# Another layout of the split Q and K in DRAM, with fewer loads and more stores

## What was changed

The DRAM tensor gets the shape (Q or K, part, row in the head pair, batch, head pair, token), so that the eight head pairs of one row and batch stand side by side, 4 KB. The 2048 tokens of one partition, which were one row of 4 KB, are now stored as one 512 B piece per batch at a distance: each part is stored by eight transfers in place of one. The loads of one batch are three for Q and three for K in each half of the partitions; a load of Q repeats its source `count` times with a stride of zero, and a load of K takes `count` parts at once. The arithmetic is the same.

```diff
@@ split_parts
                 for k, done in enumerate((hi, mid, lo)):
                     for n in range(2):
                         sp.wait_ge(done, n + 1)
-                        sp.dma_start(C.qk_parts[n, k, :, :], parts[:, n, k, :]).then_inc(stored, 16)
-                sp.wait_ge(stored, 96)
+                        for b in range(B):
+                            sp.dma_start(C.qk_parts[n, k, :, b, :, :].rearrange("r g t -> g r t"), parts[:, n, k, b * S:(b + 1) * S]).then_inc(stored, 16)
+                sp.wait_ge(stored, 96 * B)
@@ attend
-    LOADS = 4 * sum(n for _, n, _, _ in STACK) + (2 if A.key_mask is not None else 0)
+    LOADS = 4 * len(STACK) + (2 if A.key_mask is not None else 0)
@@ attend, load(n)
-                    parts = lambda w: C.qk_parts[w, :, :, n * S:(n + 1) * S].rearrange("k (g x d) t -> x k d g t", x=2, d=HD)
+                    piece = lambda w, x, k: C.qk_parts[w, k, HD * x:HD * (x + 1), n, :, :].rearrange("r g t -> r (g t)" if isinstance(k, int) else "k r g t -> k r (g t)")
+                    flat = lambda m: m.rearrange("r g t -> r (g t)")
...
                     for s0, count, qp, kp in STACK:
                         for x in range(2):
-                            for k in range(count):
-                                rows = slice(64 * x + HD * (s0 + k), 64 * x + HD * (s0 + k + 1))
-                                sp.dma_start(QS[rows, p, :, :], parts(0)[x][qp]).then_inc(stacked[p], 16)
-                                sp.dma_start(KS[rows, p, :, :], parts(1)[x][kp + k]).then_inc(stacked[p], 16)
+                            rows = slice(64 * x + HD * s0, 64 * x + HD * (s0 + count))
+                            sp.dma_start(flat(QS[rows, p, :, :]), piece(0, x, qp).unsqueeze(0).to_broadcast([count, HD, NG * S])).then_inc(stacked[p], 16)
+                            sp.dma_start(flat(KS[rows, p, :, :]), piece(1, x, slice(kp, kp + count))).then_inc(stacked[p], 16)
@@ program
-        C.qk_parts = nc.dram_tensor("qk_parts", (2, 3, P, TOK), BF16, kind="Internal").ap()
+        C.qk_parts = nc.dram_tensor("qk_parts", (2, 3, 2 * HD, B, NG, S), BF16, kind="Internal").ap()
```

## What the kernel has to compute

```python
q = q.reshape(B, S, n_head, D)      # n_head = 16, D = 8
scores = jnp.einsum('bqhd,bkhd->bhqk', q, k) * scale
p = jax.nn.softmax(jnp.where(mask, scores, -big), axis=-1)
y = jnp.einsum('bhqk,bkhd->bqhd', p, v)
x = x + y @ w_out
```

## The kernel as it stood

| | |
|---|---|
| time, median of 3 runs | 4289.13 us (4287.58 to 4300.45) |
| time of the profiled execution | 4307.23 us |
| its span | 4305.3 us |
| PE busy | 82% |
| DVE busy | 65% |
| ACT busy | 51% |
| POOL busy | 32% |
| DMA queue q1 | 132572 packets, 73.21 MB, 8.7% of 16 engines |
| `qk_parts<-parts` | 24 transfers of 512 KB, 2.6 us from issue to landing |
| `QS<-qk_parts` and `KS<-qk_parts` | 384 transfers of 32 KB each |
| `L1001 PE MATMUL psum<-KS,QS` idle before | 188.1 us, 94.2 of it for `KS<-qk_parts` |

### One profiled run, no edit

One profiled execution on the slowest core, in us unless ns is written; L12 is line 12 of the kernel. 1 busy time (PEld: TensorE's weight loads), 2 busy tenths in 40 slices (PEclk: granted clock), 3 DMA queues, 4 the chain that ended last, 5 costly groups with the idle time before them and its releaser, 6 DMA issues. The chain is left out here.

```text
span 4305.3 us, 70557 instructions
## 1 busy us (share of the span) xinstructions
PE 3508.9 (82%) x23314; PEld 2213.5 (51%) x23314; DVE 2785.1 (65%) x8756; ACT 2200.4 (51%) x5112; POOL 1365.9 (32%) x1044
## 2 busy tenths in 40 slices
PE   4834962586998899889989997999799967966888
PEld 3711331233776477557746774677477623433455
DVE  4665658565886688578848884877588645545533
ACT  1022421244886588568847873887488622323321
POOL 1210000003663466156606651664256300000000
PEclk6856975687998999999999998999899977976889
DMA  0004200321000000000010000000000004103100
GB/s 21 1 5 84 28 6 2 67 25 32 5 4 16 17 4 5 23 9 5 4 28 5 4 5 28 4 5 4 27 5 4 4 35 46 17 7 78 19 26 10
DMA packets 132936, 77.76 MB, mean 18 GB/s; under 512 B 56010, under 2 KB 124632, under 8 KB 132572
## 3 DMA queue, kind: packets, MB, share of 16 engines
q1 hardware_dynamic: 132572, 73.21, 8.7%
HBM read 52.35 MB, written 13.64 MB: 15 GB/s over the span
## 5 line engine op out<-in xcount | busy, mean ns | idle before, releaser
L1767 PE MATMUL psum<-Wqkv,xs 128*128 128x512 f32 x1152 | 629.7, 635 | 86.0 <-DVE xs L1882 54.0
L1990 POOL TENSOR_TENSOR t<-qk,TB 128x512 f32<-128x512 f32 x384 | 571.2, 1509 | 57.3 <-ACT sqk L2017 57.3
L1940 DVE CUSTOM_DVE_ANT_0 sml<-psum,win,nrq 128x160 f32<-128x160 f32 (+1 forms) x1536 | 471.6, 362 | 177.2 <-PE psum L1791 174.2
L2069 ACT ACTIVATE el<-sml,nml 128x160 f32<-128x160 f32 (+1 forms) x1536 | 510.0, 408 | 49.9 <-DVE nml L1940 48.3
L1995 POOL TENSOR_TENSOR t<-t,t 128x1024 f32<-128x1024 f32 x192 | 458.2, 2387 | 15.1
L1195 ACT ACTIVATE PT<-psum 128x1024 f32<-128x1024 f32 (+1 forms) x256 | 245.6, 969 | 404.3 <-PE psum L1038 221.1
L1998 POOL TENSOR_TENSOR t<-t,rt 128x512 f32<-128x512 f32 x192 | 204.0, 1063 | 654.7 <-DVE rt L1905 654.2
L1813 PEld LDWEIGHTS psum<-VV,pO 128*128 128x128 f32 x3072 | 379.2, 192 | 59.3 <-issue 37.3
L1813 PE MATMUL psum<-VV,pO 128*128 128x65 f32 x3072 | 389.1, 270 | 8.5 <-ACT pO L2084 6.1
L1001 PE MATMUL psum<-KS,QS 48*128 48x256 bf16 (+2 forms) x1024 | 195.9, 308 | 188.1 <-DMA KS<-qk_parts 94.2
L1791 PE MATMUL psum<-kTl,qTl 64*128 64x160 f32 (+1 forms) x3072 | 293.7, 310 | 0.0
(11 more groups left out here) (488 smaller groups left out, 6622.8 us busy)
## 6 DMA issues: line engine op xcount, KB each, us to landing
qk_parts<-parts SPq DMA_DIRECT2D x24, 512.0 KB, 2.6
QS<-qk_parts SPq DMA_DIRECT2D x384, 32.0 KB
KS<-qk_parts SPq DMA_DIRECT2D x384, 32.0 KB
Wqkv<-in_L_ffn_Wqkv_dram SPq DMA_DIRECT2D x18, 512.0 KB, 4.9
VP<-VV SPq DMA_DIRECT2D x192, 32.5 KB, 1.9
Wo<-in_L_ffn_Wo_dram SPq DMA_DIRECT2D x6, 512.0 KB, 6.1
mi<-in_mask_Bx1xSxS_ik_dram SPq DMA_DIRECT2D x1, 2048.0 KB, 8.7
WV<-in_L_ffn_expert_wv_dram SPq DMA_DIRECT2D x4, 512.0 KB
```

Of the source, the lines that this page charges most:

```text
L1767: nc.tensor.matmul(F[:, :], xs[:, u // 2 % 2, u % 2 * P:(u % 2 + 1) * P], Wqkv[:, w:w + CH], start=True, stop=True).then_inc(p_full, 1)
L1940: last = nc.vector.tensor_tensor_reduce(sm[:, c % 2, k, 0:W], SC[c % 2][:, hh, x * W:(x + 1) * W], win[:, u % 2, 0, KW - W:KW], nrq8[:, u ...
L1990: nc.gpsimd.tensor_tensor(t2[:, :, H, d * H2:(d + 1) * H2], qk[:, :, H, (1 - d) * H2:(2 - d) * H2], TB[:, u % 2, :, d * H2:(d + 1) * H2].u ...
L2069: last = nc.scalar.activation(e[:, c % 2, k, KW - W:KW], sm[:, c % 2, k, 0:W], ACT.Exp, scale=-1.0, bias=nm[:, c % 2, k:k + 1])
```

## Forecast, written ahead of the run

The prediction took waits for transfers, at split-stage ends (stores) and attention starts (loads), as the bound where the change acts. Stores +40 us and loads about -12 us summed to +28 us: 4317 us, range 4278 to 4375.

## Measured

New time over old: 1.0193, so slower.

The changed kernel takes 4373.46 us (median of 4 runs, 4367.83 to 4375.78), the kernel before took 4288.35 us beside it (4281.58 to 4300.45): ratio 1.0193, 95% interval 1.0168 to 1.0218. It is slower by 72 to 93 us. The direction is the one forecast; the size is three times the +28 us of the sum.

The account below looks back on a forecast made before the run.

Parts of the forecast that it names:

- the +28 us of the sum: Whole kernel: +40 us for stores in four split stages and about -12 us for loads, giving 4317 us.
- The stores become exposed and the kernel slower: End of each split stage: stores, hidden until now, end near 356.7 instead of 346.7, +10 us, four times; slower 0.68.
- One issue costs 0.35 us, so that 48 stores wait for the DMA engines and not for SyncE: Split stages: issue-bound only if transfers spread (48 x 0.35 us, +5 each); with eight engines, transfers take 22.3 us.
- Eight of the sixteen DMA engines carry the stores, at 29 ns per row of 512 B: Split-stage stores: eight outermost means eight engines, 16 x 29 ns = 0.46 us per store, 22.3 us for 48.
- The loads give back about 12 us: Attention starts: busiest engine's 68 rows at 163 ns take 11 us against 13.6, 2.6 us earlier four times, plus small waits.
- The strongest way to the other side: Loads and stores on all engines: issue-bound stores +5 us each, batch 0 some 8 us earlier, 4272 us; faster 0.13.

## Review

### Why the prediction was wrong in size and right in direction

The main cause of the slower kernel is the number of transfers that SyncE must issue in the split stage; once ScalarE and VectorE are done with the parts, the kernel waits for them with every compute engine idle. Forty-eight stores at 0.62 us from one to the next take 29.8 us in the first split stage; the work of ScalarE and VectorE that hid the six stores of before is over 10.9 us after the first store. The stretch from the first store to the first load grew by 71.1 us over the four stages. With only the stores put back (and the merged loads kept, reading permuted data) the kernel took 4296.22 us against 4300.98 us for the kernel before, ratio 0.9996: nothing of the loss was left. With the same 48 stores shared by two issuing engines the ratio fell from 1.0193 to 1.0096, and with the same rows in six stores to 1.0084; with 96 stores of half the size the kernel took 4451 us in a single run.

Point by point:

- **The stores become exposed and the kernel slower.** Right. The stores, which had been hidden behind compute, end 17 to 19 us later in each stage, and no compute engine runs in that time.
- **One issue costs 0.35 us, so that 48 stores wait for the DMA engines and not for SyncE.** This is the step that failed. The 0.35 us was taken over from the six old stores (128 rows of 4 KB, 0.32 us each) and from the old loads (64 rows of 512 B, 0.31 us and a gap), and no row of the kernel before showed an issue of the new pattern. An issue of the new stores takes at least 0.565 us, from the first one on. The stage was sized at 22.3 us of transfers and +10 us; it is 29.8 us and about +18 us, in all +71 us where +40 us was forecast. The DMA share in that time was 0.38 where eight full engines of sixteen give 0.50, which says that the engines were waiting as well.
- **Eight of the sixteen DMA engines carry the stores, at 29 ns per row of 512 B.** Borne out, but as the second limit. A store of the changed kernel left eight packets under 512 B (368 for 46 stores in 30 us), where an old one left sixteen; read as one for each engine that takes part, that is eight engines. With six stores for the same rows, the share stood at 49%, a row cost 29 ns, the stage took 23 us and the kernel was slower by 0.84%, 36 us. The Trainium skill, "DMA: Bandwidth & Descriptors", section on why a DMA increments its semaphore by 16, has the slowest dimensions of both sides set how many engines a transfer uses; the shares of 49% (slowest dimension eight, called eight outermost below) and 69% (sixteen outermost, nearly the same GB/s) agree.
- **The loads give back about 12 us.** They gave nothing; this term of the sum failed too. From the first load to TensorE's start the four stages took 60.7 us in place of 59.1. Two parts of the term were off. An issue of a load with two or three outermost takes 0.6 to 0.85 us, so that twelve take 7.3 us where 24 took 8.4 us. And a row of 4 KB was priced at 163 ns, from the old stores, for loads. In the stretch of the first loads the share is 0.22 for 233 such rows in 14 us, 16 x 0.22 x 14 us / 233 = 212 ns each on average. The 68 rows of the busiest engine then take 14.4 us, not 11, as long as the 13.6 us of before; TensorE starts 15.7 us after the first load, 14.7 before. The 212 ns is no fixed price: with the loads split again into 24, on eight engines, the same rows took about 400 ns each, at nearly the same rate (75 and 68 GB/s). What limits these loads at such a rate stays open. That the loads were crowded on few engines is borne out by the share of 0.22, on average 3.5 engines, where it had been 0.53, and by the kernel with 24 loads of the same layout, which had a share of 0.46 and started 7 us sooner in all. By the Trainium skill, "DMA: Bandwidth & Descriptors", section "Rules for kernel authors", a leading dimension of stride zero and c copies confines a transfer to at most c engines; the low share of 0.22 agrees.
- **The strongest way to the other side, with spread transfers and 0.35 us per issue, 4272 us.** It needed the same issue time that did not hold, and loads and stores spread over all engines, which they were not.

About 10 us of the median difference (83 us by the ratio, 72.8 us counted in the four stages) are not in the stages. They go with the short runs of the kernel before that stood beside it: against the medians of 20 later runs of that kernel (4299.07 and 4300.98 us) the difference is 72 to 74 us.

### What to carry to other kernels

Count the transfers of a stage and multiply by the time of an issue of that very pattern: a layout that makes later reads longer and fewer may be paid for with short writes, and if the stage ends by waiting for them, their issue on one engine is the sum to make. Read whether issues or engines bind it from two numbers, the distance between issues from the first one on, and the DMA share meanwhile (0.38 here). Compare that share with what the engines in use can give, which is 0.50 for eight of sixteen. Where one transfer can carry all the rows, use one: six in place of 48 gave back about half of the loss. And look at what is outermost, the slowest dimension of each side, before merging loads, since twelve loads with two or three outermost were no faster than 24.

### What the runs showed of the hardware that was not expected

- An issue of a DMA on SyncE costs by its pattern, not by its bytes: 0.320 us for 128 rows of 4 KB in order; 0.566 us for 128 rows of 512 B (8 x 16) and 0.504 us for 64 of them (4 x 16), 0.599 us with 16 x 8; 0.295 us for 8 rows of 4 KB, and 0.6 to 0.85 us for two or three times these 8 rows. With nothing queued, one store of 1024 rows of 512 B took 0.737 us, while the first of the 48 stores, with 128 such rows, took 0.724 us. The old loads, 64 rows of 512 B as well (8 x 8 in DRAM), took 0.306 us. So neither the number of rows nor their size explains it, and the rows per DMA engine don't explain it either. What in the pattern doubles it stays open.

```profile
L966 SPq DMA_DIRECT2D KS<-qk_parts x384: 264/306/1360, 366.6 to 4005.8; - x192
```

- ScalarE's queue issued 16 of the stores in 12.13 us, 0.76 us from one to the next, while SyncE's issues beside it rose from 0.566 to 0.69 us and the DMA share was 0.52. What an issue costs on ScalarE alone was not measured. The Trainium skill, "DMA: Bandwidth & Descriptors", section "Issuing engines are not separate DMA queues", says that a second issuing engine saves only the time of the sequencer, usually small beside the transfer. The saving is of that kind here, but it was not small: ratio 1.0096 in place of 1.0193.
- Rows of 512 B cost 58 ns of an engine with sixteen outermost (16 x 0.69 x 512 B / 98 GB/s) and 31 ns with eight, at 98 and 102 GB/s. So a share of 0.69 was no sign that the engines were the limit: the kernel with it was as slow as that with 0.38.
- The number of small packets tells how many engines a transfer uses, read as one for each engine: 96 for six of the old stores, 48 for six stores with eight outermost, and 368 for 46 of the 48.
